# Layer 0 of a two-layer transformer: query joins moved among the masks, a feed-forward product in two passes, and half of it moved later

## The diff under test

The first feed-forward weights are kept as plain signs, exact in the rounded type, so that the first layer takes two passes in place of three, and alpha becomes the scale of the Gelu. The second half of the hidden units (in `m0`) is computed first, ahead of `scores` of the last quarter; the first half (in `m1`) comes after `values` of quarter 2. The join of the last query item goes from behind the mask of quarter 2 to ahead of the residual sum and that mask. The mask of the last quarter is split, and the join of the next sequence's first query item stands between its two halves. `scores` waits for each bank's mask by itself. In the setup, the per-block multiplications by alpha fall away for the first weights.

```diff
@@ scores (TensorE)
                 pe.wait_ge(item_ready, q_item(b, u) + 1)
-                reach(pe, mask_ready, 2 * n)
                 for j in range(2):
+                    reach(pe, mask_ready, 2 * n - 1 + j)
@@ first_layer (TensorE)
-                    last = product(bank[:, c * S:(c + 1) * S], bw1h[:, rows], bw1l[:, rows], xnTh[par][:], xnTl[par][:])
+                    out = bank[:, c * S:(c + 1) * S]
+                    t.matmul(out, sign1T[:, rows], xnTh[par][:], start=True, stop=False)
+                    last = t.matmul(out, sign1T[:, rows], xnTl[par][:], start=False, stop=True)
@@ body (TensorE)
                 if cur:
-                    first_layer(m1, 0, par)
                     reach(pe, x1a, b)
                     first_layer(m0, 1, par)
                 if cur:
                     scores(b, 3, par)
                     values(n + 2, 2, vv[par])
+                    first_layer(m1, 0, par)
...
-                        pe.wait_ge(gh_ready, 2 * b + 2)
+                        pe.wait_ge(gh_ready, 2 * b + 1)
...
-                        pe.wait_ge(gh_ready, 2 * b + 1)
+                        pe.wait_ge(gh_ready, 2 * b + 2)
@@ ScalarE
+            def gelu(b, turn, bank, half):
+                act.wait_ge(f_done, 2 * b + turn + 1)
+                for c in range(2):
+                    k = 2 * half + c
+                    last = a.activation(gh[:, k, :], bank[:, c * S:(c + 1) * S], ACT.Gelu, bias=b1[:, k:k + 1], scale=alpha[:, k:k + 1])
+                last.then_inc(gh_ready, 1)
...
                 if cur:
-                    for half in range(2):
...
+                    gelu(b, 0, m0, 1)
...
                 if cur:
                     copy_out(n + 2, 2, oT[par])
+                    gelu(b, 1, m1, 0)
@@ VectorE, ahead of the passes
-            parts = ((wk, wkh, wkl), (wv, wvh, wvl), (wq, wqh, wql), (w["bw1T"], bw1h, bw1l))
+            parts = ((wk, wkh, wkl), (wv, wvh, wvl), (wq, wqh, wql))
@@ body (VectorE)
                     mask(b, 1)
                     join(q_item(b, 2), slot_of(par, 3), qs[2], landed(b, par, 3))
                     cosine(q_item(b, 3), slot_of(par, 4), qs[3])
+                    join(q_item(b, 3), slot_of(par, 4), qs[3], landed(b, par, 4))
...
                 if cur:
                     mask(b, 2)
-                    join(q_item(b, 3), slot_of(par, 4), qs[3], landed(b, par, 4))
...
                 if cur:
-                    mask(b, 3)
+                    mask(b, 3, pairs=(0,))
                 if nxt:
                     join(q_item(b + 1, 0), slot_of(nb, 1), qs[0], landed(b + 1, nb, 1))
+                if cur:
+                    mask(b, 3, pairs=(1,))
+                if nxt:
                     cosine(q_item(b + 1, 1), slot_of(nb, 2), qs[1])
```

More of the change, by code:

```diff
@@ L98, in layer0_loads @@
     wv = flat[0][:, at:at + NKV * HD]
-    at += NKV * HD
-    w["bw1T"] = flat[0][:, at:at + HID]
     w["wtap"] = flat[1][:, 0:TAPS * CH].rearrange("p (k h) -> p k h", k=TAPS)
@@ L140, in setup_block @@
         ta, tb = sb("sign_pos", [P, HID]), sb("sign_neg", [P, HID])
-        alpha = sb("alpha", [P, HB + 1])
+        alpha = w["alpha"]
         bw = sb("bw_rows", [P, 2, HID])
@@ L202, in _ @@
             act.wait_ge(s_turn, 1)
-            nc.scalar.activation(w["bw1T"], pt[0][:], ACT.Copy).then_inc(s_cp, 1)
+            nc.scalar.activation(w["sign1T"][:], pt[0][:], ACT.Copy).then_inc(s_cp, 1)
             act.wait_ge(s_turn, 2)
@@ L222, in _ @@
                 step(v.tensor_scalar(tb[:], src, 0.0, None, ALU.is_lt))
[L223 to L228, removed]
+                if m == 0:
+                    v.tensor_tensor(bw[:, m, :], ta[:], tb[:], ALU.subtract).then_inc(s_bw, 1)
+                else:
+                    step(v.tensor_tensor(ta[:], ta[:], tb[:], ALU.subtract))
+                    step(v.scalar_tensor_tensor(tb[:], ta[:], alpha[:, HB:HB + 1], src, ALU.mult, ALU.subtract))
+                    v.tensor_tensor(bw[:, m, :], tb[:], src, ALU.add).then_inc(s_bw, 1)
                 dve.wait_ge(s_bw, m + 1)
@@ L295, in layer0_block @@
         wq, wqh, wql, wk, wkh, wkl, wv, wvh, wvl, wo, rope_c, rope_s, decay, b1, b2, gate, rmsw, ident, flip, rownum = w["layer0"]
-        bw1h, bw1l = w["bw1h"], w["bw1l"]
+        sign1T, alpha = w["sign1T"], w["alpha"]
         loads, s_w, s_x = w["layer0_loads"], w["s_weights"], w["s_x"]
@@ L729, in moments, with mask @@
                 last.then_inc(ready, 1)
-            def mask(b, u):
+            def mask(b, u, pairs=(0, 1)):
                 n = QUARTERS * b + u
-                for j in range(2):
+                for j in pairs:
                     dve.wait_ge(s_done, 2 * n + j + 1)
@@ L1539, in build_program @@
         with ExitStack() as first:
-            w["bw1h"] = first.enter_context(nc.sbuf_tensor("bw1T_high", [P, HID], F32R))
-            w["bw1l"] = first.enter_context(nc.sbuf_tensor("bw1T_low", [P, HID], F32R))
+            w["sign1T"] = first.enter_context(nc.sbuf_tensor("sign1T", [P, HID], F32R))
+            w["alpha"] = first.enter_context(nc.sbuf_tensor("alpha", [P, HB + 1], F32))
             w["bw2T"] = first.enter_context(nc.sbuf_tensor("bw2T", [P, HID], F32))
```

## What the kernel has to compute

```python
def _binarize(w):
    alpha = mean(abs(w), axis=1, keepdims=True)
    return w + stop_gradient(alpha * sign(w) - w)
xn = _layernorm(x)
# attention
q, k, v = xn @ Wq.T, xn @ Wk.T, xn @ Wv.T           # split into heads
q, k = _apply_rope(q, cos, sin), _apply_rope(k, cos, sin)
scores = einsum('bhtd,bhsd->bhts', q, k) * decay_mask
attn = einsum('bhts,bhsd->bhtd', scores, v) @ Wo.T   # the chunked form is the same sum
# feed-forward
h = gelu(einsum('bsd,hd->bsh', xn, _binarize(w1)) + b1, approximate=False)
ffn = einsum('bsh,dh->bsd', h, _binarize(w2)) + b2
x = x + attn + ffn
```

## Where the time went without the edit

| | |
|---|---|
| time, median of 3 runs | 1623.12 us (1620.96 to 1625.22) |
| profiled execution, time and span | 1623.25 us, span 1621.3 us |
| TensorE busy from 400 to 600 us | 197.14 us of 200, granted clock 1.00 |
| VectorE busy in the same stretch | 158.82 us |
| ScalarE busy in the same stretch | 88.32 us |
| GpSimd busy in the same stretch | 43.13 us |

### Its profile

The page is one execution under the profiler, slowest core; times in us unless marked ns, Lnnn a source line. Parts: engine busy times, 40 slices in busy tenths (PEclk is TensorE's granted clock), DMA queues, the critical chain, the costliest instruction groups (busy, mean ns, idle before and its releaser), DMA issues. The chain is left out here.

```text
span 1621.3 us, 39869 instructions
## 1 busy us (share of the span) xinstructions
PE 1464.4 (90%) x12452; PEld 1282.6 (79%) x12453; DVE 1008.3 (62%) x2288; ACT 635.3 (39%) x1413; POOL 469.7 (29%) x708
## 2 busy tenths in 40 slices
PE   0699999999999999999996999766699999999898
PEld 0588888888888888888885788644599999999787
DVE  5488787887878878788783489322244444444355
ACT  1244344443444434444342223211244444444365
POOL 2112121222212222122121067672133333333332
PEclk9999999999999999999998899899799999999999
DMA  8123332323323233232332433999611111111176
GB/s 258 41 71 78 89 91 73 88 75 88 92 73 88 75 88 91 74 88 75 88 91 80 142 113 118 314 361 303 182 49 47 48 47 46 49 46 49 36 240 177
DMA packets 180979, 175.13 MB, mean 108 GB/s; under 512 B 25687, under 2 KB 155482, under 8 KB 180698
## 3 DMA queue, kind: packets, MB, share of 16 engines
q1 hardware_dynamic: 156474, 142.80, 31.0%
q0 software_dynamic: 8448, 17.58, 3.0%
q10 hardware_dynamic: 16016, 14.23, 2.8%
HBM read 84.45 MB, written 48.12 MB: 82 GB/s over the span
## 5 line engine op out<-in xcount | busy, mean ns | idle before, releaser
L737 DVE TENSOR_TENSOR probs<-bank_s,decay 128x768 f32<-128x768 f32 x256 | 233.0, 951 | 7.2 <-PE bank_s L509 6.5
L509 PE MATMUL bank_s<-q_roped,k_roped 64*128 64x256 f32 (+1 forms) x2048 | 204.8, 340 | 14.5 <-DVE q_roped L751 14.5
L1359 POOL DMA_INDIRECT scratch_shares<-slot_result,slot_home x136 | 130.2, 957 | 297.4 <-DVE slot_home L1335 292.5
L509 PEld LDWEIGHTS bank_s<-q_roped,k_roped 64*128 64x128 f32 x2048 | 168.8, 189 | 46.3 <-issue 21.5
L521 PE MATMUL bank_av<-probs,v_rows 128*64 128x256 f32 (+1 forms) x2048 | 195.8, 334 | 0.2 <-ACT attn_outT L632 0.2
L632 ACT ACTIVATE attn_outT<-bank_av 128x512 f32<-128x512 f32 x128 | 76.7, 599 | 253.4 <-PE bank_av L521 253.4
L521 PEld LDWEIGHTS bank_av<-probs,v_rows 128*64 128x64 f32 x2048 | 127.6, 137 | 53.2 <-issue 1.4
L1338 DVE TENSOR_TENSOR slot_rowsT_low<-bank_rowsT,slot_rowsT_high 128x128 fp32r<-128x128 f32 x136 | 39.7, 292 | 208.8 <-ACT slot_rowsT_high L1314 208.8
L1310 ACT ACTIVATE silu_a<-bank_a 128x448 f32<-128x448 f32 x136 | 74.0, 544 | 220.9 <-PE bank_g L1267 220.9
L628 ACT ACTIVATE head_rows<-bank_q 128x512 f32<-128x512 f32 x160 | 95.7, 598 | 161.3 <-PE bank_q L488 139.1
L446 POOL TENSOR_SCALAR ln_var_eps<-ln_mean_var 128x2 f32<-128x2 f32 x64 | 14.3, 223 | 483.2 <-issue 269.2
(11 more groups left out here) (267 smaller groups left out, 3277.1 us busy)
## 6 DMA issues: line engine op xcount, KB each, us to landing
head_turned<-head_rows SPq DMA_DIRECT2D x640, 64.0 KB, 2.0
toeplitz<-scratch_kpad SPq DMA_DIRECT2D x24, 1024.0 KB, 10.8
scratch_slot_in<-zero_rows SPq DMA_DIRECT2D x34, 264.0 KB, 2.8
slot_rows<-scratch_slot_in SPq DMA_DIRECT2D x136, 66.0 KB, 1.8
taps_then_toeplitz<-scratch_kpad SPq DMA_DIRECT2D x8, 1024.0 KB, 11.2
expert_shares<-scratch_shares SPq DMA_DIRECT2D x32, 256.0 KB, 4.1
x<-in_x SPq DMA_DIRECT2D x8, 512.0 KB, 7.3
scratch_x2T<-x2T SPq DMA_DIRECT2D x32, 128.0 KB, 1.8
```

The source lines that it names most:

```text
L509: last = t.matmul(bank_s[j][:, h, c * S:c * S + S - c * P], kf[par][r, u // 2, c * P:(c + 1) * P], qs[u][r, j, c * P:S], start=True, stop= ...
L737: v.tensor_tensor(pp[u % 2][:, j], bank_s[j][:, :, 0:SCW], decay[:, 2 * u + j], ALU.mult).then_inc(mask_ready, 1)
L1359: g.indirect_dma_start(d["shares"], bass.IndirectOffsetOnAxis(ap=home[at][:, 0:1], axis=0), orow[ring][:], None).then_inc(stored[ring], 16)
```

## A guess before measuring

VectorE's chain to the join opening the next pass was taken to bound layer 0: 1.6 us more waiting less 0.9 us of mask gives 0.7 us, 20 us over some 30 passes, less a little: 1641 us, range 1614 to 1654 us.

## On the chip

New time over old: 1.0181, so slower.

The changed kernel took 1653.35 us in the median of 4 runs (1650.77 to 1655.04); the kernel before took 1624.17 us beside it (1620.96 to 1625.47). The ratio is 1.0181, with a 95% interval of 1.016 to 1.0202: slower by 29 us. The profiled execution of the changed kernel has a span of 1653.2 us, that of before 1621.3 us.

A forecast was written before the change was run, and what follows sets the result against it.

The forecast's parts named there:

- What ends last in a pass: Layer 0: VectorE, running 11.2 us without a gap from residual sum to opening join, ends last; scores wait 0.34 us.
- TensorE's saving: First layer, per pass: four fewer matmuls save 0.47 us of TensorE, which goes into a longer wait.
- When the quarters land: Last query item's transfers: last lands at about 480.4 us, so VectorE stands still 1.6 us longer ahead of the residual sum.
- What the split mask gives: VectorE: half of the last mask, 0.9 us, leaves the chain ahead of the join that opens the next pass.
- The step that was mis-sized: Layer 0 passes: the join that opens the next pass comes 0.7 us later, 20 us over some 30 passes.
- the deduction for GpSimd: Opening join: a little taken off the 20 us, unsized, since the join's collision with GpSimd may shift.
- The other side: Quarters land by residual sum, TensorE gains 0.8 us per pass, about 1598 us; faster by over 0.3% had chance 0.17.

## Afterwards

### Why the prediction was right, and where its sum fell short

The measured cause is the join of the last query item, which the change puts ahead of the residual sum. Its turned quarters, the four pieces that DMAs move to other partitions, have not landed there: VectorE stands 3.11 us per pass for four transfers, where it stood 1.48 us for the output projection, and everything that opens the next pass comes behind it. With that join alone moved, in the kernel before, the time was 1657.3 us against 1623.1 us; with it alone put back, the changed kernel took 1629.2 us in place of 1653.4 us; with the order kept and two of the four transfers issued by ScalarE, so that the last landed 0.95 us earlier, it took 1628.6 us. The moves also add up: the first layer in two passes, with half of it moved later, takes the time from 1623.8 to 1619.0 us, the split of the last mask from there to 1629.2 us, and the early join from there to 1653.4 us.

- **What ends last in a pass.** The prediction said VectorE's unbroken run up to the join that opens the next pass, not TensorE, though TensorE is busy for 197 of 200 us. That held. With the two-pass signs and the moved half alone, TensorE saves 0.47 us per pass and the pass shortens by 0.12 us; the kernel took 1619.0 us, 5 us less than before. The forecast that TensorE's saving goes into waiting held nearly whole. In the changed kernel the waiting is not where the pass opens, though: the opening scores wait 0.16 us for the join, where it was 0.34 us, and TensorE waits 0.70 us for the mask of quarter 2, which the early join has made late.
- **When the quarters land.** The prediction put the last landing 3.77 us behind the end of the copy. The trace after shows 3.84 us. VectorE's start was put 1.6 us later, and the start-to-start distance grew by 1.64 us.
- **What the split mask gives.** The prediction took 0.9 us off VectorE's run, which it read as 11.2 us without a gap; that is the distance to the opening scores, and to the end of the join it was 11.04 us with short gaps in it. The run shortened by 1.09 us, to 9.95 us. The half mask gives 0.94 us of that (1.81 us from the mask to the join, now 0.87 us), and most of the rest is the cosine of the next query item, which no longer waits 0.2 us for its copy; with the join alone moved it doesn't wait either.
- **The step that was mis-sized.** The prediction came to 0.7 us per pass from these two, took every other part of the pass as unchanged, and took a little off the sum because the collision of the join with GpSimd might shift. The two together gave 0.55 us (1.64 - 1.09), yet the pass grew by 0.87 us. The term that the prediction left out is 0.30 us between the opening scores and the copy of the last query item (11.45 to 11.75 us): the half mask behind the join holds up the second bank of those scores by 0.12 us, and the logits that VectorE then reaches later hold up the second layer by 0.19 us. What the split takes off the path ahead of the join it partly puts back behind it. And the deduction for GpSimd was wrong: one of the join's operations is as slow as before (1.01 us after, where it was 1.05 us before). Outside the passes, 3.7 us more lie behind the opening of the last one, where TensorE's scores took 2.93 us in place of 1.58 us at a granted clock of 0.83. So 1641 us was forecast, 18 us above the 1623.1 us known then, and 29 us came.
- **The other side.** The prediction's way to a faster kernel was that the quarters land by the time the residual sum is ready. They land 1.6 us after it. Even with the join put back behind the mask, where no such wait arises, the kernel took 1629.2 us, so its 1598 us was not there either: the copy of the next query item shares a buffer with the last one and waits for its join, the opening join then waits 0.85 us for its own quarters, and it starts 1.80 us behind the start of the mask, where it was 1.81 us with the mask whole.

For the pace of the transfers, the Trainium skill, page "DMA: Bandwidth & Descriptors", section "Issuing engines are not separate DMA queues", says that starting DMAs from several engines saves only the time that the sequencer needs to start them. The traces agree: with two queues the median from issue to landing stayed at 2.0 us, and what was won, 0.95 us, is less than the two issues of 0.59 us that left SyncE's row, as ScalarE's own issues took 0.69 us each in the median. Here that issue time was on the path, since four transfers stood in one row behind the copy.

### What to carry to other kernels

Before an operation is moved ahead in an in-order engine's list, add up when its data lands (end of the producer, the issue times of all transfers in the row, the landing time) and compare it with the time at which the engine would reach it: a gap on the engine can only be filled by work whose data is there. Being busy for 197 of 200 us did not make TensorE the one that ends last; the wait ahead of the first instruction of a pass told it, 0.34 us for VectorE. And when a piece is taken from ahead of a critical operation and put behind it, look at who waits for the piece in the next pass: splitting the last mask alone cost 10 us here.

### What the runs showed of the hardware

Four transfers in a row from one queue took 3.84 us from the end of the copy to the start of the join, to the hundredth the same in three kernels (490.50 to 494.34 us in the changed one, 484.22 to 488.06 us with the join put back, 490.25 to 494.09 us with the early join alone in the kernel before). Moving two of them to ScalarE's queue took 0.95 us off that wait.

A multiplication of VectorE of one size, 128 x 512 from two tiles, took 0.68 or 0.69 us in most places and 1.01 us where GpSimd's addition of two tiles ran at the same time, in the changed kernel at 502.49 us. GpSimd's timeline of that kernel:

```profile
502.22 0.73 POOL L472 TENSOR_TENSOR x<-x,xn 128x256 f32 x1
```

The Trainium skill, page "SBUF — State Buffer", section "Who interferes with whom", says that a VectorE instruction with two inputs in SBUF contends with a GpSimd instruction that reads SBUF, and that whichever issues second waits. The trace agrees in direction: GpSimd began first, and the multiplication was 0.33 us longer. It began 0.46 us ahead of GpSimd's recorded end, and such recorded spans are rough. Three more kernels give the same relation: with 0.65 us of GpSimd's addition left the multiplication was 0.52 us longer (two queues; 487.75 us, GpSimd to 488.40 us), with 0.36 us left 0.22 us longer (the join put back; 488.06 us, GpSimd to 488.42 us), and with 0.35 us left 0.22 us longer (the two-pass signs and the moved half alone; 484.65 us, GpSimd to 485.00 us). Each time it is what was left less some 0.13 us. In the kernel before, VectorE's multiplication began first (487.99 us, GpSimd 488.16 us); GpSimd began with 0.52 us of it left, and GpSimd's addition took 1.11 us in place of 0.73 us.
